# A ring of three weight buffers instead of four, with x1row made on GpSimd, four PSUM accumulators and a two-part h2row

## The chip, the cores and the metric

The kernel runs on all 8 cores of one Trainium2 chip. Every core runs the same program on its own 1024 of the 8192 rows and reads the whole weight matrix; the cores exchange nothing. The time of a run is that of the slowest core, in device microseconds (us).

## The reference

```python
def _layernorm(x, axis=-1, eps=1e-5):
    m = jnp.mean(x, axis=axis, keepdims=True)
    v = jnp.var(x, axis=axis, keepdims=True)
    return (x - m) / jnp.sqrt(v + eps)
...
def _L0_attn_ref(x):            # x: (1, 8192, 4096)
    b, c, l = x.shape
    q = jnp.transpose(x, (2, 0, 1))
    scores = jnp.einsum('lnc,lmc->lnm', q, q) / scale
    prob = jax.nn.softmax(scores, axis=-1)
    msg = jnp.einsum('lnm,lmc->lnc', prob, q)
    return x + jnp.transpose(msg, (1, 2, 0))

def _L0_ffn_ref(x, weight, bias, kk, aa):
    w_b = aa * jnp.tanh(kk * weight)
    y = jnp.einsum('bsi,oi->bso', x, w_b)
    return y + bias
...
x = x + _L0_attn_ref(_layernorm(x, axis=-1))
x = x + _L0_ffn_ref(_layernorm(x, axis=-1), L0_ffn_weight, L0_ffn_bias, L0_ffn_kk, L0_ffn_aa)
```

The batch is 1, so the softmax runs over one element and is 1: the attention part returns twice its input. The first line is therefore x1 = x + 2 * layernorm(x), one scale and one shift per row (`a1`, `b1` in the kernel). The second layernorm of x1 is again a scale and a shift of x per row (`s2`, `b2`). What is left is one product of 8192 x 4096 by 4096 x 4096 with tanh of the weights, plus bias and x1.

## The kernel before

A core has 8 row tiles of 128 rows (index t) and 8 column strips of 512 output columns (index j). A group p is one (j, t) pair; the groups run strip by strip, all eight t within a strip. One group is 32 matmuls of 128x512 (index c over 4096 inputs) into one PSUM accumulator `pp`.

Each engine has its program written out in order, with semaphores between them.

- **SyncE** loads x tile t (2 MB) into `xA` or `xB` in turn. From t = 2 it first waits for both `h2row` halves (`s_acth`) and `x1row` (`s_ax1`) of tile t - 2, which read that buffer.
- **VectorE**, for each t: mean and variance of x (8 `bn_stats`), then Newton steps for the two inverse square roots, then the row scales in `sc` (`s_stats`). Within the same loop, and after it, it finishes groups (`evac_group`): it adds bias to the loaded `zcols` (a 128x512 piece of x1), then adds the PSUM result into the one buffer `outfin` (`s_ev`); the store of group p - 1 must have landed (`s_out`).
- **ScalarE**, for each t: two tanh pieces, then the first half of the normalised row tile (`h2row`, bf16) and its DMA transpose into `h2T`, one tanh piece, the second half and its transpose, then `x1row` (fp32, 128x4096), then one tanh piece. Thus 32 of the 128 tanh pieces (strips 0 and 1) are made beside the row tiles; call this the row stage. The other 96 (strips 2 to 7) follow in one run.
- A tanh piece is 1/16 of a strip: 256 input rows by 512 columns, 512 KB of fp32 weights, loaded by ScalarE's own queue into a slot of the ring `wraw` and turned into bf16 in `wbt`, which holds two strips. The first piece of strip j (from j = 2) waits until TensorE has finished strip j - 2 (`s_mm`).
- **TensorE** waits for `h2T` of its row tile, for a free PSUM buffer (`s_ev`), and for tanh pieces: one by one in strips 0 and 1, the whole strip from strip 2 on.
- **GpSimd** issues the store of `x1row` to the scratch tensor `zscr` (2 MB), the loads of `zcols` back from it, and the output stores.

Which weight transfer is issued where is set by two lines in `w_tanh`, which run behind tanh piece i:

```python
k = wi["dma"]
if k < NWSUB and k <= i + WRING - 2:
    scalar.wait_ge(s_tanh, max(0, k - WRING + 1))
    w_dma(scalar, k)
```

`wi["dma"]` starts at `WRING`, since that many transfers are issued at the very start.

## Time and profile before

| | us |
|---|---|
| median of 2 runs | 661.45 (659.15 to 663.75) |
| the profiled execution | 662.57 |
| its span on the slowest core (core 1) | 661.0 |
| spans of the eight cores | 644.1 to 661.0 |
| TensorE busy in that span | 463.4 (70%) |
| ScalarE busy | 209.2 (32%) |
| VectorE busy | 166.9 (25%) |
| GpSimd busy | 74.4 (11%) |

The profile is of one execution on its slowest core. Its first 256 us or so are the row stage, in which TensorE has little to do; after that TensorE runs almost without a gap. Busy time of GpSimd here is the issuing of its DMAs.

### The profile page before, as it was taken

The numbers are of one execution on the slowest core, as the hardware profiler recorded it, in microseconds if no ns is written. First come the engines' busy times: TensorE is split into PE (matmuls) and PEld (weight loads), VectorE is DVE, ScalarE is ACT, GpSimd is POOL, SyncE is SP. The second block draws the span as 40 slices with busy tenths as digits, with TensorE's granted clock in tenths as the row PEclk, the third lists the DMA queues.
The fourth block names the chain that finished last, engine by engine and source line by source line (L and its number), as shares of the span: only waits on it lengthen the run. The fifth ranks groups of instructions, "written<-read, shape, count | busy, mean of one in ns | idle before, by whom it ended". The sixth has DMA issues, their size and how long they took to land.

```text
span 661.0 us, 6535 instructions; the slowest of 8 cores (644.1 to 661.0 us)
## 1 busy us (share of the span) xinstructions
PE 463.4 (70%) x2048; PEld 202.1 (31%) x2048; DVE 166.9 (25%) x440; ACT 209.2 (32%) x153; POOL 74.4 (11%) x140
## 2 busy tenths in 40 slices
PE   0003201086050554999999999998999999999997
PEld 0000000032020121444444444443444444444443
DVE  0570632066061502122121212112221211221121
ACT  2043625326271540322434233232423324330000
POOL 0000000000000011111111101111111111111110
PEclk9999999998575776999999999999999999999999
DMA  5659898897989885688888698888858867972211
GB/s 195 218 102 320 208 323 274 219 324 197 342 215 320 247 227 173 205 229 236 234 257 243 189 234 236 218 188 254 260 186 255 260 224 211 269 205 80 81 63 63
DMA packets 82113, 145.13 MB, mean 220 GB/s; under 512 B 38048, under 2 KB 38048, under 8 KB 80032
## 3 DMA queue, kind: packets, MB, share of 16 engines
q10 hardware_dynamic: 68096, 75.51, 40.2%
q0 software_dynamic: 11392, 50.34, 25.4%
q1 hardware_dynamic: 2592, 18.88, 9.4%
q8 instruction: 17, 0.28, 0.2%
q14 instruction: 16, 0.13, 0.1%
HBM read 102.76 MB, written 33.55 MB: 206 GB/s over the span
## 4 chain that ended last, share of the span: by engine, by line
PE 50%; DMA 31%; DVE 6%; ACT 5%; issue 4%; ACTq 4%; DVEq 1%; POOL 0%; SPq 0%; POOLq 0%
PE pp L268 50%; DMA h2T<-h2row 11%; DMA out<-outfin 9%; DMA zcols<-zscr 6%; DMA xA<-x 3%; ACT h2row L241 2%; DVE st L155 2%; DMA wraw<-wt 2%; ACTq L244 2%; DVE outfin L138 1%; ACT x1row L248 1%; ACTq L236 1%; ACT h2row L234 1%; ACTq L196 1%; DVE tq L121 1%
## 5 line engine op out<-in xcount | busy, mean ns | idle before, releaser
L268 PE MATMUL pp<-wbt,h2T 128*128 128x512 bf16 x2048 | 463.4, 389 | 192.8 <-ACT wbt L211 74.8
L268 PEld LDWEIGHTS pp<-wbt,h2T 128*128 128x128 bf16 x2048 | 202.1, 99 | 453.6 <-issue 224.6
L211 ACT ACTIVATE wbt<-wraw,kkv 128x1024 bf16<-128x1024 f32 x128 | 145.1, 1145 | 313.2 <-DMA wraw<-wt 184.8
L138 DVE TENSOR_TENSOR outfin<-pp,zcols 128x512 f32<-128x512 f32 x64 | 44.3, 692 | 279.3 <-DMA out<-outfin 172.0
L133 DVE TENSOR_TENSOR zcols<-zcols,bias_oc 128x512 f32<-128x512 f32 x64 | 44.1, 689 | 136.8 <-DMA zcols<-zscr 136.7
L289 POOL DMA_DIRECT2D out<-outfin x64 | 34.8, 544 | 349.3 <-DVE outfin L138 340.8
L282 POOL DMA_DIRECT2D zcols<-zscr x64 | 35.0, 547 | 1.3 <-issue 1.2
L307 POOL DMA_DIRECT2D zscr<-x1row x8 | 4.4, 552 | 232.7 <-ACT x1row L248 232.7
L155 DVE BATCH_NORM_STATS2 st<-xA 128x6 f32<-128x512 f32 x32 | 19.4, 677 | 42.2 <-DMA xA<-x 42.2
L155 DVE BATCH_NORM_STATS2 st<-xB 128x6 f32<-128x512 f32 x32 | 19.4, 679 | 14.1 <-DMA xB<-x 14.1
L234 ACT ACTIVATE h2row<-xA,sc 128x2048 bf16<-128x2048 f32 x4 | 8.4, 2090 | 37.8 <-DVE sc L186 37.8
L248 ACT ACTIVATE x1row<-xA,sc 128x4096 f32<-128x4096 f32 x4 | 15.2, 3800 | 7.9 <-issue 7.9
L248 ACT ACTIVATE x1row<-xB,sc 128x4096 f32<-128x4096 f32 x4 | 15.2, 3800 | 7.8 <-issue 7.8
L241 ACT ACTIVATE h2row<-xB,sc 128x2048 bf16<-128x2048 f32 x4 | 8.4, 2093 | 3.6 <-DMA h2T<-h2row 3.6
L241 ACT ACTIVATE h2row<-xA,sc 128x2048 bf16<-128x2048 f32 x4 | 8.4, 2093 | 3.5 <-DMA h2T<-h2row 3.5
L234 ACT ACTIVATE h2row<-xB,sc 128x2048 bf16<-128x2048 f32 x4 | 8.3, 2085 | 1.4 <-DVE sc L186 1.4
L123 DVE SCALAR_TENSOR_TENSOR rr<-tq,rr 128x1 f32<-128x1 f32 x48 | 7.7, 160 | 3.9 <-issue 0.3
L119 DVE TENSOR_TENSOR tq<-rr 128x1 f32<-128x1 f32 x48 | 7.7, 159 | 3.6
L121 DVE TENSOR_SCALAR tq<-tq,tt 128x1 f32<-128x1 f32 x32 | 6.8, 214 | 2.5
L211 ACT ACT_TABLE_LOAD x1 | 1.3, 1283 | 8.6 <-DMA aav<-aa 8.6
L121 DVE TENSOR_SCALAR tq<-tq,t 128x1 f32<-128x1 f32 x16 | 3.4, 214 | 1.2
L157 DVE BATCH_NORM_AGGREGATE mv<-st 128x2 f32<-128x48 f32 x8 | 3.0, 372 | 0.6
(16 smaller groups left out, 16.8 us busy)
## 6 DMA issues: line engine op xcount, KB each, us to landing
wraw<-wt ACTq DMA_DIRECT2D x128, 512.0 KB, 6.2
zscr<-x1row POOLq DMA_DIRECT2D x8, 2048.0 KB, 16.4
zcols<-zscr POOLq DMA_DIRECT2D x64, 256.0 KB, 6.4
out<-outfin POOLq DMA_DIRECT2D x64, 256.0 KB, 4.6
xA<-x SPq DMA_DIRECT2D x4, 2048.0 KB, 16.7
xB<-x SPq DMA_DIRECT2D x4, 2048.0 KB, 17.0
bias_oc<-bias SPq DMA_DIRECT2D x8, 256.0 KB, 9.5
h2T<-h2row ACTq DMA_TRANSPOSE x16, 4.4
```

The lines of the kernel that those rows point to most:

```text
L121: vector.tensor_scalar(w, q, t_ap, -0.5, ALU.mult, ALU.mult)
L133: vector.tensor_add(zsl, zsl, bias_oc[:, (j % 2) * OW:(j % 2 + 1) * OW])
L138: vector.tensor_add(outfin[:, :], pps[p % 2][:, :], zsl).then_inc(s_ev, 1)
L155: vector.bn_stats(st6[:, 6 * k:6 * k + 6], xb[:, 512 * k:512 * (k + 1)])
L211: scalar.activation(wbt[:, (j % 2) * NC * OW + sd * 1024:(j % 2) * NC * OW + (sd + 1) * 1024], wraw[:, (i % WRING) * 1024:(i % WRING) * 10 ...
L234: scalar.activation(h2row[:, :], xb[:, 0:2048], AF.Identity, bias=b2[:, 0:1], scale=s2[:, 0:1]).then_inc(s_acth, 1)
L241: scalar.activation(h2row[:, :], xb[:, 2048:4096], AF.Identity, bias=b2[:, 0:1], scale=s2[:, 0:1]).then_inc(s_acth, 1)
L244: scalar.dma_start_transpose(out=h2T3[:, 16:32, t * 128:(t + 1) * 128], in_=h2row[:, :]).then_inc(s_h2T, 16)
L248: scalar.activation(x1row[:, :], xb[:, :], AF.Identity, bias=b1[:, 0:1], scale=a1[:, 0:1]).then_inc(s_ax1, 1)
L268: mm = tensor.matmul(pps[p % 2][:, :], h2T[:, c * rows + t * 128:c * rows + (t + 1) * 128], wbt[:, (j % 2) * NC * OW + c * OW:(j % 2) * NC ...
L282: gpsimd.dma_start(out=zcols[:, (p % 2) * OW:(p % 2 + 1) * OW], in_=zscr[t * 128:(t + 1) * 128, j * OW:(j + 1) * OW]).then_inc(s_zc[p % 2] ...
L289: gpsimd.dma_start(out=out[t * 128:(t + 1) * 128, j * OW:(j + 1) * OW], in_=outfin[:, :]).then_inc(s_out, 16)
```

## The change

It does five things. `WRING` goes from 4 to 3, so that the ring holds three weight pieces, and the two lines above then issue transfer i + 1 behind tanh piece i, where they issued i + 2. `h2row` gets room for both halves, and the wait of each half becomes one for the transpose of the same half of the row tile before. `x1row` is made by GpSimd with a `tensor_scalar`, ahead of its own store, and no longer by ScalarE. PSUM has four accumulators instead of two, so that group p waits for the evacuation of group p - 4. The Newton steps go from 4 and 2 to 3 and 1 per row tile.

```diff
--- before.py
+++ after.py
@@ -18,7 +18,7 @@
 OW = D // NJ
 NC = D // 128
 NSUB = 16
-WRING = 4
+WRING = 3
 EPS = 1e-5
 
 _CACHED = {}
@@ -54,7 +54,7 @@
         xA = ee(nc.sbuf_tensor("xA", [128, D], F32))
         xB = ee(nc.sbuf_tensor("xB", [128, D], F32))
         x1row = ee(nc.sbuf_tensor("x1row", [128, D], F32))
-        h2row = ee(nc.sbuf_tensor("h2row", [128, D // 2], BF16))
+        h2row = ee(nc.sbuf_tensor("h2row", [128, D], BF16))
         h2T = ee(nc.sbuf_tensor("h2T", [128, NC * rows], BF16))
         wraw = ee(nc.sbuf_tensor("wraw", [128, WRING * 1024], F32))
         wbt = ee(nc.sbuf_tensor("wbt", [128, 2 * NC * OW], BF16))
@@ -70,8 +70,7 @@
         rr = ee(nc.sbuf_tensor("rr", [128, 4], F32))
         sc = ee(nc.sbuf_tensor("sc", [128, 5 * nt], F32))
         tq = ee(nc.sbuf_tensor("tq", [128, 2], F32))
-        pp0 = ee(nc.psum_tensor("pp0", [128, OW], F32))
-        pp1 = ee(nc.psum_tensor("pp1", [128, OW], F32))
+        ppb = [ee(nc.psum_tensor(f"pp{i}", [128, OW], F32)) for i in range(4)]
         s_bc = ee(nc.semaphore("s_bc"))
         s_x = [ee(nc.semaphore("s_x0")), ee(nc.semaphore("s_x1"))]
         s_stats = ee(nc.semaphore("s_stats"))
@@ -89,7 +88,7 @@
         block = ee(nc.Block())
 
         xbufs = [xA, xB]
-        pps = [pp0, pp1]
+        pps = ppb
         h2T3 = h2T.ap().rearrange("p (c s) -> p c s", c=NC, s=rows)
 
         @block.sync
@@ -135,7 +134,7 @@
             if p >= 1:
                 vector.wait_ge(s_out, 16 * p)
             vector.drain()
-            vector.tensor_add(outfin[:, :], pps[p % 2][:, :], zsl).then_inc(s_ev, 1)
+            vector.tensor_add(outfin[:, :], pps[p % 4][:, :], zsl).then_inc(s_ev, 1)
 
         @block.vector
         def _(vector):
@@ -163,7 +162,7 @@
                 vector.reciprocal(rr[:, 0:1], t_ap)
                 vector.drain()
                 vector.tensor_scalar_min(rr[:, 0:1], rr[:, 0:1], 1.0)
-                r1s = newton(vector, (0, 1), t_ap, 4)
+                r1s = newton(vector, (0, 1), t_ap, 3)
                 r1 = rr[:, r1s:r1s + 1]
                 a1 = sc[:, 5 * t:5 * t + 1]; b1 = sc[:, 5 * t + 1:5 * t + 2]
                 s2 = sc[:, 5 * t + 2:5 * t + 3]; b2 = sc[:, 5 * t + 3:5 * t + 4]
@@ -179,7 +178,7 @@
                 vector.reciprocal(rr[:, 2:3], a1)
                 vector.drain()
                 vector.tensor_mul(rr[:, 2:3], rr[:, 2:3], r1)
-                r2s = newton(vector, (2, 3), t2[:, t:t + 1], 2)
+                r2s = newton(vector, (2, 3), t2[:, t:t + 1], 1)
                 r2 = rr[:, r2s:r2s + 1]
                 vector.drain()
                 vector.scalar_tensor_tensor(s2, a1, aav[:, 0:1], r2, ALU.mult, ALU.mult)
@@ -230,23 +229,21 @@
                 s2 = sc[:, 5 * t + 2:5 * t + 3]; b2 = sc[:, 5 * t + 3:5 * t + 4]
                 xb = xbufs[t % 2]
                 scalar.wait_ge(s_stats, t + 1)
-                scalar.wait_ge(s_h2T, 32 * t)
-                scalar.activation(h2row[:, :], xb[:, 0:2048], AF.Identity,
+                if t >= 1:
+                    scalar.wait_ge(s_h2T, 32 * (t - 1) + 16)
+                scalar.activation(h2row[:, 0:2048], xb[:, 0:2048], AF.Identity,
                                   bias=b2[:, 0:1], scale=s2[:, 0:1]).then_inc(s_acth, 1)
                 scalar.drain()
                 scalar.dma_start_transpose(out=h2T3[:, 0:16, t * 128:(t + 1) * 128],
-                                           in_=h2row[:, :]).then_inc(s_h2T, 16)
+                                           in_=h2row[:, 0:2048]).then_inc(s_h2T, 16)
                 w_tanh(scalar, 1)
-                scalar.wait_ge(s_h2T, 32 * t + 16)
-                scalar.activation(h2row[:, :], xb[:, 2048:4096], AF.Identity,
+                if t >= 1:
+                    scalar.wait_ge(s_h2T, 32 * t)
+                scalar.activation(h2row[:, 2048:4096], xb[:, 2048:4096], AF.Identity,
                                   bias=b2[:, 0:1], scale=s2[:, 0:1]).then_inc(s_acth, 1)
                 scalar.drain()
                 scalar.dma_start_transpose(out=h2T3[:, 16:32, t * 128:(t + 1) * 128],
-                                           in_=h2row[:, :]).then_inc(s_h2T, 16)
-                if t >= 1:
-                    scalar.wait_ge(s_zw, 16 * t)
-                scalar.activation(x1row[:, :], xb[:, :], AF.Identity,
-                                  bias=b1[:, 0:1], scale=a1[:, 0:1]).then_inc(s_ax1, 1)
+                                           in_=h2row[:, 2048:4096]).then_inc(s_h2T, 16)
                 w_tanh(scalar, 1)
             while wi["tanh"] < NWSUB:
                 w_tanh(scalar, 1)
@@ -255,8 +252,8 @@
         def _(tensor):
             for p, (j, t) in enumerate(G):
                 tensor.wait_ge(s_h2T, 32 * (t + 1))
-                if p >= 2:
-                    tensor.wait_ge(s_ev, p - 1)
+                if p >= 4:
+                    tensor.wait_ge(s_ev, p - 3)
                 last_tw = -1
                 for c in range(NC):
                     need = j * NSUB + c // 2 + 1
@@ -266,7 +263,7 @@
                     elif c == 0 and j >= 2:
                         tensor.wait_ge(s_tanh, NSUB * (j + 1))
                     mm = tensor.matmul(
-                        pps[p % 2][:, :],
+                        pps[p % 4][:, :],
                         h2T[:, c * rows + t * 128:c * rows + (t + 1) * 128],
                         wbt[:, (j % 2) * NC * OW + c * OW:(j % 2) * NC * OW + (c + 1) * OW],
                         start=(c == 0), stop=(c == NC - 1))
@@ -303,7 +300,13 @@
                     store(si); si += 1
 
             for t in range(nt):
-                gpsimd.wait_ge(s_ax1, t + 1)
+                a1 = sc[:, 5 * t:5 * t + 1]; b1 = sc[:, 5 * t + 1:5 * t + 2]
+                gpsimd.wait_ge(s_stats, t + 1)
+                if t >= 1:
+                    gpsimd.wait_ge(s_zw, 16 * t)
+                gpsimd.tensor_scalar(x1row[:, :], xbufs[t % 2][:, :], a1[:, 0:1], b1[:, 0:1],
+                                     ALU.mult, ALU.add).then_inc(s_ax1, 1)
+                gpsimd.drain()
                 gpsimd.dma_start(out=zscr[t * 128:(t + 1) * 128, :], in_=x1row[:, :]).then_inc(s_zw, 16)
                 emit_s(max(0, t - 2))
                 emit_z(max(0, t - 1))
```

ScalarE's program around the end of row tile 0 and the start of row tile 1. L211 is a tanh piece, L196 a weight transfer, L234 and L241 are the halves of `h2row`, L237 and L244 their transposes, L248 is `x1row`; `s_w0` to `s_w3` are the slots of the ring. Before:

```order
9 L244 DMA_TRANSPOSE h2T<-h2row 128x16x128
10 L248 ACTIVATE x1row<-xA,sc 128x4096
11 L211 ACTIVATE wbt<-wraw,kkv 128x1024 [waits s_w3]
12 L196 DMA wraw<-wt 128x2x512 [waits s_tanh]
13 L211 ACTIVATE wbt<-wraw,kkv 128x1024 [waits s_w0]
14 L196 DMA wraw<-wt 128x2x512 [waits s_tanh]
15 L211 ACTIVATE wbt<-wraw,kkv 128x1024 [waits s_w1]
16 L196 DMA wraw<-wt 128x2x512 [waits s_tanh]
17 L234 ACTIVATE h2row<-xB,sc 128x2048 [waits s_stats,s_h2T]
18 L237 DMA_TRANSPOSE h2T<-h2row 128x16x128
```

After (L210 is a tanh piece, L195 a weight transfer, L245 the second transpose):

```order
9 L245 DMA_TRANSPOSE h2T<-h2row 128x16x128
10 L210 ACTIVATE wbt<-wraw,kkv 128x1024 [waits s_w0]
11 L195 DMA wraw<-wt 128x2x512 [waits s_tanh]
12 L210 ACTIVATE wbt<-wraw,kkv 128x1024 [waits s_w1]
13 L195 DMA wraw<-wt 128x2x512 [waits s_tanh]
14 L210 ACTIVATE wbt<-wraw,kkv 128x1024 [waits s_w2]
15 L195 DMA wraw<-wt 128x2x512 [waits s_tanh]
16 L234 ACTIVATE h2row<-xB,sc 128x2048 [waits s_stats,s_h2T]
17 L237 DMA_TRANSPOSE h2T<-h2row 128x16x128
```

`x1row` is gone from the row, and where slot `s_w3` followed `s_w2` the ring now comes round to `s_w0`: each tanh piece waits for the transfer that is issued directly behind the piece ahead of it.

ScalarE's program where the run of 96 pieces begins (strip 2), before:

```order
102 L211 ACTIVATE wbt<-wraw,kkv 128x1024 [waits s_w3]
103 L196 DMA wraw<-wt 128x2x512 [waits s_tanh]
104 L211 ACTIVATE wbt<-wraw,kkv 128x1024 [waits s_mm,s_w0]
105 L196 DMA wraw<-wt 128x2x512 [waits s_tanh]
106 L211 ACTIVATE wbt<-wraw,kkv 128x1024 [waits s_w1]
107 L196 DMA wraw<-wt 128x2x512 [waits s_tanh]
108 L211 ACTIVATE wbt<-wraw,kkv 128x1024 [waits s_w2]
109 L196 DMA wraw<-wt 128x2x512 [waits s_tanh]
```

After:

```order
94 L210 ACTIVATE wbt<-wraw,kkv 128x1024 [waits s_w1]
95 L195 DMA wraw<-wt 128x2x512 [waits s_tanh]
96 L210 ACTIVATE wbt<-wraw,kkv 128x1024 [waits s_mm,s_w2]
97 L195 DMA wraw<-wt 128x2x512 [waits s_tanh]
98 L210 ACTIVATE wbt<-wraw,kkv 128x1024 [waits s_w0]
99 L195 DMA wraw<-wt 128x2x512 [waits s_tanh]
100 L210 ACTIVATE wbt<-wraw,kkv 128x1024 [waits s_w1]
101 L195 DMA wraw<-wt 128x2x512 [waits s_tanh]
```

Pieces and transfers alternate as before, on three slots: the transfer between two pieces now belongs to the next piece, not to the one after the next.

GpSimd's program from row tile 2 to row tile 4, before:

```order
6 L282 DMA zcols<-zscr 128x512 [waits s_zw]
7 L307 DMA zscr<-x1row 128x4096 [waits s_ax1]
8 L289 DMA out<-outfin 128x512 [waits s_ev]
9 L282 DMA zcols<-zscr 128x512 [waits s_zw]
10 L307 DMA zscr<-x1row 128x4096 [waits s_ax1]
11 L289 DMA out<-outfin 128x512 [waits s_ev]
12 L282 DMA zcols<-zscr 128x512 [waits s_zw,s_ev]
```

After:

```order
9 L307 TENSOR_SCALAR x1row<-xA,sc 128x4096 [waits s_stats,s_zw]
10 L310 DMA zscr<-x1row 128x4096
11 L279 DMA zcols<-zscr 128x512 [waits s_zw]
12 L307 TENSOR_SCALAR x1row<-xB,sc 128x4096 [waits s_stats,s_zw]
13 L310 DMA zscr<-x1row 128x4096
14 L286 DMA out<-outfin 128x512 [waits s_ev]
15 L279 DMA zcols<-zscr 128x512 [waits s_zw]
16 L307 TENSOR_SCALAR x1row<-xA,sc 128x4096 [waits s_stats,s_zw]
17 L310 DMA zscr<-x1row 128x4096
```

The computation of `x1row` stands ahead of its store, and behind the output store and the `zcols` load of the row tile before it.

## Rows read from the trace of the kernel before

**Rows 1.** The page of the slowest core: its span
```profile
span 661.0 us, 6535 instructions; the slowest of 8 cores (644.1 to 661.0 us)
```

**Rows 2.** Chain that ended last, from 440 us: start, duration, what
```profile
448.83 207.37 PE pp L268 x960
...
657.67 0.54 POOL out L289
```

**Rows 3.** Waits from 300 us on: total us, times, longest
```profile
ACT wbt L211 <- DMA wraw<-wt: 163.7, 65, 6.9
...
ACT wbt L211 <- PE pp L268: 32.2, 5, 9.4
...
PE pp L268 <- DVE outfin L138: 3.0, 2, 2.6
```

**Rows 4.** ScalarE timeline, third to fourth strip: start us, duration us
```profile
315.45 0.37 ACTq L196 DMA_DIRECT2D wraw<-wt  x1
321.01 1.15 ACT L211 ACTIVATE wbt<-wraw,kkv 128x1024 bf16<-128x1024 f32 x1 [4.49 <-PE pp L268]
...
326.21 1.15 ACT L211 ACTIVATE wbt<-wraw,kkv 128x1024 bf16<-128x1024 f32 x1 [3.01 <-DMA wraw<-wt]
326.28 0.37 ACTq L196 DMA_DIRECT2D wraw<-wt  x1
...
376.27 1.15 ACT L211 ACTIVATE wbt<-wraw,kkv 128x1024 bf16<-128x1024 f32 x1 [6.48 <-PE pp L268]
```

**Rows 5.** Tile wraw, 300 to 590 us: landing of its 83 transfers
```profile
DMA to landing us min/median/max: 4.3/6.2/10.1
```

**Rows 6.** Tile wraw, 182.3 to 188 us: one transfer alone
```profile
DMA to landing us min/median/max: 3.8/3.8/3.8
```

**Rows 7.** Core 3, tile wraw, 374.8 us: first transfer of a strip
```profile
DMA to landing us min/median/max: 3.4/3.4/3.4
```

**Rows 8.** DMA issues, 590 us to the end: median us to landing
```profile
out<-outfin POOLq DMA_DIRECT2D x10, 256.0 KB, 2.4
```

**Rows 9.** Stretches: busy us of each engine, granted clock, DMA share, GB/s
```profile
105.00:155.00 50.00, 20.06 (x75) 7.44 (x76) 13.77 (x48) 18.53 (x12) 2.70 (x5) 1.00 0.92 286
256.00:260.00 4.00, 3.21 (x8) 1.17 (x9) 1.14 (x2) 0.00 (x0) 1.09 (x2) 0.50 0.26 77
314.00:376.00 62.00, 62.00 (x289) 28.13 (x288) 12.02 (x19) 20.49 (x18) 9.82 (x18) 1.00 0.81 239
```

**Rows 10.** TensorE timeline from 230 us
```profile
256.79 13.56 PE L268 MATMUL pp<-wbt,h2T 128*128 128x512 bf16 x54 [11.92 <-DVE outfin L138]
```

**Rows 11.** ScalarE timeline, row tile 1 to row tile 2
```profile
74.26 3.80 ACT L248 ACTIVATE x1row<-xB,sc 128x4096 f32<-128x4096 f32 x1 [1.92 <-issue]
...
77.97 3.41 ACT L211 ACTIVATE wbt<-wraw,kkv 128x1024 bf16<-128x1024 f32 x3
...
83.43 11.47 ACTq L237 DMA_TRANSPOSE h2T<-h2row  x1
...
97.01 2.09 ACT L241 ACTIVATE h2row<-xA,sc 128x2048 bf16<-128x2048 f32 x1 [0.86 <-DMA h2T<-h2row]
```

**Rows 12.** Tile wraw, 80.2 us: one transfer behind x and zscr
```profile
DMA to landing us min/median/max: 14.8/14.8/14.8
```

**Rows 13.** Tile h2row, whole run: duration ns min/median/max; landing
```profile
L237 ACTq DMA_TRANSPOSE h2T<-h2row x8: 2082/11384/13157, 38.3 to 227.6; - x8
L244 ACTq DMA_TRANSPOSE h2T<-h2row x8: 1756/1792/1867, 45.0 to 238.4; - x8
...
DMA to landing us min/median/max: 4.4/4.4/15.2
```

**Rows 14.** Tile x1row, whole run: the landing of its 8 stores
```profile
DMA to landing us min/median/max: 9.3/16.4/17.3
```

**Rows 15.** The page, part 5: groups of instructions
```profile
L155 DVE BATCH_NORM_STATS2 st<-xA 128x6 f32<-128x512 f32 x32 | 19.4, 677 | 42.2 <-DMA xA<-x 42.2
...
L248 ACT ACTIVATE x1row<-xA,sc 128x4096 f32<-128x4096 f32 x4 | 15.2, 3800 | 7.9 <-issue 7.9
```


## The prediction

> **What bounds the kernel now.** I read the chain that ended last first, because it says which engine the end hangs on. TensorE runs 960 matmuls in one piece up to the last evacuation [rows 2]: 207.37 us for 30 groups, 6.91 us for one, 55.3 us for a strip of eight. The waits from 300 us on agree: TensorE lost 3.0 us to VectorE there and nothing that the view lists to ScalarE [rows 3]. So from about 266 us to the end the time is seven strips of matmuls; the first pieces of strips 3 and 4 start 55.26 us apart [rows 4], which puts the end of strip 0 at 321.01 - 55.26 = 265.75 us. The same rows show who is next in line: ScalarE waited 163.7 us for weights in 65 pieces, against 32.2 us for TensorE to free a strip [rows 3]. Five waits of 32.2 us in all are the whole slack of the weight stream, some 6 us in 55. Ahead of that lies the row stage, with TensorE busy 20 us of 50 and the DMA engines 92% busy [rows 9].
>
> **The ring of three** is the part that decides. How many weight transfers are in flight is what the reader should take from the order of the instructions. Before, transfer i + 2 is issued behind tanh piece i, so while ScalarE waits for i + 1 two are in flight. After, transfer i + 1 is issued behind piece i, and piece i + 1 waits for just that one. Nothing hides its landing time any more: one piece costs the landing plus two small steps. A transfer issued at 326.28 stands 0.07 us behind its piece's start at 326.21 [rows 4]; I take the same again between landing and the next piece, 0.14 us together. The 1.15 us of the tanh itself run beside the next transfer.
>
> The landing of a lone transfer in the run of 96 pieces is not in the trace of before, so it is bounded. From above: 6.2 us, the median with two in flight [rows 5], which shared the engines and so would be too much. From below: 3.8 us for one alone between two transposes on this core [rows 6], and 3.4 us for the first of a strip on core 3 [rows 7]. In the run it also meets the `zcols` loads and output stores, two pieces of 256 KB for each group, or 16 for the 16 weight pieces of a strip. An output store alone lands in 2.4 us [rows 8]; 256 KB more cost 3.8 - 2.4 = 1.4 us. One such piece for each weight transfer, met perhaps a third of the time, adds 0.4 us. I take 4.2 us, hence 4.34 us for a piece, near the lone rows because the DMA engines will be less loaded than their 0.81 of before [rows 9]. The ends kept for the range are 3.8 (3.95 for a piece) and 5.0 (5.1).
>
> A strip's 16 pieces then take 69.4 us where its matmuls take 55.3. TensorE, which waits for a whole strip of pieces from strip 2 on, is no longer the bound; it idles some 14 us for every strip. The point from which this decides is 55.3 / 16 = 3.46 us for a piece, a landing of 3.32 us, below every one of the three rows.
>
> The Trainium skill, page "DMA: Bandwidth & Descriptors", section "Latency and other measured facts", says that lighter HBM load makes the fixed cost of a DMA smaller. Whether it matters here depends on where 3.8 and 3.4 us go when all eight cores ask for less; a landing of 3.4 us throughout would make a piece 3.54 us and the whole 76 us shorter than by my value. It is the first rival below.
>
> **The row stage.** Its end matters as the point P at which TensorE finishes strip 0, because the first piece of strip 2 waits for that. Four edits bear on it.
>
> *PSUM of four.* The second transpose of row tile 7 was issued at 238.4 [rows 13] and lands 4.4 us later, at 242.8. Yet the last group of strip 0 started at 256.79, released by VectorE's evacuation [rows 10]. With four accumulators it needs evacuation 3, done an iteration of VectorE's loop earlier. The group took 265.75 - 256.79 = 9.0 us, its first 4 us at a granted clock of 0.50, the lower level of 1.2 GHz, after 11.9 us of idleness [rows 9, 10]. So P becomes 242.8 + 9.0 = 251.8 instead of 265.75 if ScalarE keeps its pace: a gain of 14 us. Later in the run the edit gives nothing, as only 3.0 us of such waits are left [rows 3].
>
> *x1row.* ScalarE loses 3.8 us for each row tile [rows 11, 15]. But those 3.8 us were cover: the weight transfers issued beside them landed in that time, and three tanh pieces followed without a wait [rows 11]. From the end of the second transpose to the next `h2row` it was 81.3 - 74.26 = 7.0 us. Now there are three pieces, with two full landings between them. The first of these stands behind the load of x that SyncE issues when `h2row` and `x1row` are done. A weight transfer behind x and the store of `zscr` landed only after 14.8 us [rows 12]; with `x1row` made earlier the two big transfers overlap less, and one of 2 MB alone took 9.3 us [rows 14]. So: 9 + 3.8 + three tanh at 1.14 = 16.2 us, which is 9 us more. Against it, the first transpose of a row tile blocked ScalarE for 11.4 us in the median and for 2.1 at the least [rows 13]. I take that block for a wait for the same traffic, so what is now waited for ahead of it is no longer waited for in it: 2 to 9 us back, and another 0.9 for the wait of the second half that the larger `h2row` removes [rows 11]. Net between -2 and +5 us for each of seven row tiles, so -10 to +35 us; I take +1 for each, 7 us, as the DMA engines at 92% [rows 9] have the same bytes to move and leave little room either way. P = 259.
>
> *GpSimd as the maker of x1row* appears nowhere in the trace. From below 3.8 us as on ScalarE, or less: a gain isn't excluded, as `x1row` can start beside `h2row`. From above, twice VectorE's 8 x 0.677 = 5.4 us for a row of 4096 [rows 15], 10.8 us. What is queued behind it on GpSimd is its own store, then an output store and a `zcols` load. It waits for the previous store to land, 16.4 us in the median [rows 14]; 10.8 + 16.4 = 27.2 us is just the 27 us between two row tiles (`h2row` halves of seven tiles in the same place: L237 from 38.3 to 227.6, 189.3 / 7 [rows 13]). I take 6 us, nearer to the two engines' own times, and hidden. The Trainium skill, "GPSIMD Engine Reference", section "When to use GPSIMD", speaks against such a move: elementwise work belongs on VectorE, GpSimd being about twice slower for two inputs but roughly at line rate for one. No row here shows either; by line rate it stays hidden, by the factor of two it would be the 10.8 us of the third rival.
>
> *Newton steps.* Two fewer, each three small instructions and their drains, some 0.75 us together, so 1.5 us off each row tile's statistics on VectorE. After the first row tile ScalarE rarely waits for them longer than that. Cost and gain: nothing within my precision, and inside the rounding of P.
>
> **The sum.** P 259.0; first piece of strip 2, already loaded, 1.15; 95 further pieces at 4.34, 412.3; the last strip on TensorE 55.3, plus 2.0 since it starts at the lower clock after a gap, as the group in rows 10 did (9.0 against 6.91); from the last matmul (448.83 + 207.37 = 656.2) to the end of the span 4.8 [rows 1, 2]. Span 734.6, own time with the 1.6 us between 661.0 and 662.57 736.2. The profiled execution lay 1.1 us above the median of 661.45, so I forecast **735 us**, 11% slower.
>
> **Rivals.**
> 1. *The weights stay hidden*, the one on the other side, at 3.46 us for a piece or less. Then seven strips follow P without a gap: 251.8 + 7 x 55.3 + 4.8 + 1.6 = 645 us, 2.4% faster, since the gain of PSUM is kept. For it: 3.4 us on core 3. Against: that was one transfer at the start of a strip, this core shows 4.3 at the least in its 83 [rows 5], and the slowest core counts. 4%. Between it and the forecast lie pieces of 3.5 to 3.9 us, 655 to 692 us: 7%.
> 2. *The landing stays long*, since it comes from latency and from the other cores' traffic and not from the second transfer: 5.1 to 5.6 us for a piece, 95 x 5.2 = 494, 818 us. For it: with two in flight the median was 6.2 at 0.81 of the DMA engines' time, less than saturated. Against: 3.8 alone. 13%.
> 3. *The row stage grows.* Both serial landings of a row tile, not one, fall behind 2 MB transfers (14.8 us each), or GpSimd at 10.8 us becomes its pace: +10 us for each of seven tiles, P 329, 805 us. For it: rows 12. Against: after the first wait the big transfers have landed. 12%.
> 4. *The change doesn't thin out the queue as I read it*, and two transfers stay in flight: the pace is (55.3 - 6) / 16 = 3.1 us as before and the time is that of rival 1. The order shows the ring of three with one transfer between two pieces, so I add nothing for it.
>
> **How the numbers follow.** The forecast with its own spread (pieces of 3.95 to 5.1 us, P 242 to 285) has the remaining 64%. The range takes in the low end, 3.95 with P 251 (690 us), and at the top 5.1 with P 275, or rivals 2 and 3 in part: 690 to 825 us. About what a measurement of this kernel can tell from no change is 2%, so 648 to 675 us is "same". Rival 1 gives 3% faster and 1% same; of the 7% between I count 4% as same. Faster 0.03, same 0.05, slower 0.92.
>
> **What would show it.** In the timeline of ScalarE from strip 2 on, pieces some 4.3 us apart, evenly, each released by the weight DMA, with a median landing near 4.2 us in place of 6.2; TensorE idle some 14 us ahead of each strip from the second on, released by the tanh piece; no ScalarE wait for TensorE after the first. The DMA engines' busy share in a strip falls from 0.81 to about 0.65. In the row stage: the last group of strip 0 right behind its transpose, the first transposes shorter than 11 us, waits for weights ahead of `h2row`. I am wrong if the pieces stand 55.3 us to 16, if the landing stays at 5 or more, or if strip 0 ends far from 259 us.

## The result and the profile after

The changed kernel took 794.97 us in the median (788.27 to 814.63, 11 runs) against 659.86 us for the kernel before in the same sessions. The ratio is 1.201, 95% interval 1.197 to 1.206: 20% slower. Medians and ranges here are of all executions; ratios, and what is worked out from them, leave out those in which a die or a core ran some per cent longer than usual, as happens now and then with any of these kernels. The profiled execution took 805.84 us, 11 us over the median. The steps below are read from its slowest core, core 3 with 804.3 us; the next one, core 2, took 792.6 us and stands for the median better, so its numbers, or those of all eight cores, are given beside those of core 3 where they differ.

The page of the changed kernel: span, busy time, and TensorE's share and granted clock in 40 slices.

```profile
span 804.3 us, 6444 instructions; the slowest of 8 cores (769.6 to 804.3 us)
...
PE 474.5 (59%) x2048; PEld 204.8 (25%) x2048; DVE 156.7 (19%) x392; ACT 180.1 (22%) x145; POOL 105.9 (13%) x148
...
PE   0001211183404469954994999399529955993997
...
PEclk9999999997757779986998899699859996997999
```

TensorE does the same 2048 matmuls in 474.5 us where it took 463.4, but its run of nines is broken by a dip in each strip, and the granted clock drops in the same slices. The chain that ended last shows why (start, duration, what):

```profile
287.71 9.09 PE pp L265 x32
297.01 4.46 DMA wraw<-wt
301.62 4.16 DMA wraw<-wt
...
737.71 3.36 DMA wraw<-wt
...
742.45 57.06 PE pp L265 x256
```

Before, 207.37 us of this chain's last stretch were one run of 960 matmuls [rows 2]. Now TensorE has it only for the last group of strip 0 and the last strip; the 440 us between are the landings of 95 weight transfers, one behind the other. The waits from 300 us on (total us, times, longest) answer to [rows 3]:

```profile
ACT wbt L210 <- DMA wraw<-wt: 335.2, 95, 6.4
...
PE pp L265 <- ACT wbt L210: 101.2, 6, 24.5
```

ScalarE's waits for weights have doubled from 163.7 us, it no longer waits for TensorE, and TensorE waits six times for a strip's tanh pieces, 12.3 to 24.5 us each (84.9 to 95.1 us in all on the other cores). ScalarE's timeline across the start of strip 5 shows that each piece waits for its own transfer, at a pace that changes:

```profile
510.44 1.15 ACT L210 ACTIVATE wbt<-wraw,kkv 128x1024 bf16<-128x1024 f32 x1 [3.46 <-DMA wraw<-wt]
510.51 0.37 ACTq L195 DMA_DIRECT2D wraw<-wt  x1
513.94 1.15 ACT L210 ACTIVATE wbt<-wraw,kkv 128x1024 bf16<-128x1024 f32 x1 [2.36 <-DMA wraw<-wt]
...
534.14 1.15 ACT L210 ACTIVATE wbt<-wraw,kkv 128x1024 bf16<-128x1024 f32 x1 [4.72 <-DMA wraw<-wt]
...
541.01 1.15 ACT L210 ACTIVATE wbt<-wraw,kkv 128x1024 bf16<-128x1024 f32 x1 [5.72 <-DMA wraw<-wt]
```

and TensorE's beside it:

```profile
515.23 29.94 PE L265 MATMUL pp<-wbt,h2T 128*128 128x512 bf16 x126 [13.59 <-ACT wbt L210]
```

From the later part of TensorE's 13.6 us of idleness the landings are short, and they stay so into its run, until its first group is evacuated at 525.10 us. Once `zcols` loads and output stores run again, the landings grow. The tile `wraw` in the quiet stretch (508 to 526 us), beside the groups of the strip before (455 to 508 us), and beside those of this strip (534 to 570 us), min/median/max:

```profile
DMA to landing us min/median/max: 3.3/3.4/3.5
```

```profile
DMA to landing us min/median/max: 3.6/4.6/5.9
```

```profile
DMA to landing us min/median/max: 6.5/6.7/7.0
```

The last stretch is the worst of this core, and nothing in the trace says why: its strip 5 took 5.17 us for a piece, its other strips 4.4 to 4.9.

From the first piece of strip 2 (296.94 us) to the last of strip 7 (741.16) it is 444.2 us, 4.68 us for each of 95 pieces; on the seven other cores it is 4.50 to 4.58. The DMA engines were less loaded for it, as the row for 490 to 570 us says (last figures: clock, DMA share, GB/s), against 0.81 in [rows 9]:

```profile
490.00:570.00 80.00, 66.41 (x296) 29.45 (x295) 12.19 (x18) 18.37 (x16) 10.22 (x19) 0.91 0.57 164
```

In the row stage the last group of strip 0 now stands directly behind its transpose (11.06 us idle, released by `h2T`), as it should with four accumulators:

```profile
287.71 32.60 PE L265 MATMUL pp<-wbt,h2T 128*128 128x512 bf16 x141 [11.06 <-DMA h2T<-h2row]
```

but that transpose comes late, and the transposes have changed places. Tile `h2row` (duration ns min/median/max) against [rows 13]:

```profile
L237 ACTq DMA_TRANSPOSE h2T<-h2row x8: 1987/2036/7955, 35.0 to 276.7; - x8
L245 ACTq DMA_TRANSPOSE h2T<-h2row x8: 3203/11002/16305, 40.5 to 282.0; - x8
...
DMA to landing us min/median/max: 4.3/7.6/37.5
```

Before, the first transpose of a row tile was held up (11.4 us) and the second was not (1.8). Now the first is free at 2.0 and the second is held for 11.0.

ScalarE's waits from its first to its last `h2row` (total us, times, longest) say what that costs. "issue" is time for which the view names no releaser; ahead of a tanh piece it is mostly the hold of a transpose. Before, 40 to 228 us, the holds were there and waits for weights were not:

```profile
ACT wbt L211 <- issue: 67.2, 7, 13.3
...
ACT wbt L211 <- DMA wraw<-wt: 0.8, 1, 0.8
```

After, 35 to 277 us, the weight waits have come on top, and the holds have not shrunk:

```profile
ACT wbt L210 <- DMA wraw<-wt: 100.6, 16, 21.6
ACT wbt L210 <- issue: 76.6, 12, 14.9
```

`x1row` itself costs GpSimd what it cost ScalarE:

```profile
118.47 3.98 POOL L307 TENSOR_SCALAR x1row<-xB,sc 128x4096 f32<-128x4096 f32 x1 [33.97 <-DVE sc L185]
123.20 0.58 POOL L310 DMA_DIRECT2D zscr<-x1row  x1 [0.74 <-issue]
```

Its store went out at 123.20 us; ScalarE had issued the second transpose of that row tile at 123.28 and was held there for 12.95 us:

```profile
117.94 2.04 ACTq L237 DMA_TRANSPOSE h2T<-h2row  x1
...
123.28 12.95 ACTq L245 DMA_TRANSPOSE h2T<-h2row  x1
```

What the DMA engines did from 124 to 136 us shows what held it (queue, packets, MB, share of the 16 engines). q1 is SyncE's queue with the load of x, issued at 123.34 us, q0 GpSimd's with the store, q10 ScalarE's own:

```profile
q1 hardware_dynamic: 142, 2.08, 58.9%
q0 software_dynamic: 120, 1.95, 37.9%
q10 hardware_dynamic: 110, 0.03, 1.1%
```

The two big transfers took 97% of the engines' time, and ScalarE's queue moved next to nothing until they were through.

### The profile page after: what moved, and what is told of

The parts are those of the page before. It is cut to its first block, busy times and chain, and to the rows that moved or that the text cites. A ratio compares the mean times of both kernels' runs of the same rounds, so it can differ in the third digit from the quotient of the medians.

```text
span 804.3 us, 6444 instructions; the slowest of 8 cores (769.6 to 804.3 us)
## 1 busy us (share of the span) xinstructions
PE 474.5 (59%) x2048; PEld 204.8 (25%) x2048; DVE 156.7 (19%) x392; ACT 180.1 (22%) x145; POOL 105.9 (13%) x148
## 4 chain that ended last, share of the span: by engine, by line
DMA 70%; ACTq 13%; PE 8%; issue 3%; ACT 3%; DVE 2%; DVEq 0%; SPq 0%; POOL 0%; POOLq 0%
DMA wraw<-wt 67%; PE pp L265 8%; ACTq L245 7%; ACTq L237 3%; DMA xA<-x 2%; ACTq L236 2%; DVE st L154 1%; ACT h2row L242 1%; ACT wbt L210 1%; ACTq L195 1%; DMA h2T<-h2row 1%; ACTq L244 1%; ACT h2row L234 1%; ACTq L209 0%; DVE tq L120 0%
## 5 line engine op out<-in xcount | busy, mean ns | idle before, releaser
L265 PE MATMUL pp<-wbt,h2T 128*128 128x512 bf16 x2048 | 474.5, 396 | 325.0 <-ACT wbt L210 172.8
L265 PEld LDWEIGHTS pp<-wbt,h2T 128*128 128x128 bf16 x2048 | 204.8, 101 | 594.2 <-issue 371.8
L210 ACT ACTIVATE wbt<-wraw,kkv 128x1024 bf16<-128x1024 f32 x128 | 146.8, 1148 | 528.4 <-DMA wraw<-wt 439.3
L307 POOL TENSOR_SCALAR x1row<-xB,sc 128x4096 f32<-128x4096 f32 x4 | 15.5, 3865 | 87.4 <-DVE sc L185 62.7
L307 POOL TENSOR_SCALAR x1row<-xA,sc 128x4096 f32<-128x4096 f32 x4 | 15.6, 3912 | 75.0 <-DVE sc L185 50.5
L234 ACT ACTIVATE h2row<-xA,sc 128x2048 bf16<-128x2048 f32 x4 | 8.3, 2088 | 25.6 <-DVE sc L185 25.6
L234 ACT ACTIVATE h2row<-xB,sc 128x2048 bf16<-128x2048 f32 x4 | 8.3, 2078 | 0.0
L122 DVE SCALAR_TENSOR_TENSOR rr<-tq,rr 128x1 f32<-128x1 f32 x32 | 5.1, 160 | 2.9 <-issue 0.5
L118 DVE TENSOR_TENSOR tq<-rr 128x1 f32<-128x1 f32 x32 | 5.1, 160 | 2.7 <-issue 0.4
L120 DVE TENSOR_SCALAR tq<-tq,tt 128x1 f32<-128x1 f32 x24 | 5.1, 214 | 2.2 <-issue 0.4
L184 DVE SCALAR_TENSOR_TENSOR sc<-sc,aav,rr 128x1 f32<-128x1 f32 x8 | 1.8, 220 | 0.7
```

Of the source, the lines that this page charges most:

```text
L210: scalar.activation(wbt[:, (j % 2) * NC * OW + sd * 1024:(j % 2) * NC * OW + (sd + 1) * 1024], wraw[:, (i % WRING) * 1024:(i % WRING) * 10 ...
L234: scalar.activation(h2row[:, 0:2048], xb[:, 0:2048], AF.Identity, bias=b2[:, 0:1], scale=s2[:, 0:1]).then_inc(s_acth, 1)
L265: mm = tensor.matmul(pps[p % 4][:, :], h2T[:, c * rows + t * 128:c * rows + (t + 1) * 128], wbt[:, (j % 2) * NC * OW + c * OW:(j % 2) * NC ...
L307: gpsimd.tensor_scalar(x1row[:, :], xbufs[t % 2][:, :], a1[:, 0:1], b1[:, 0:1], ALU.mult, ALU.add).then_inc(s_ax1, 1)
```

## The experiments

Two theories stood at the start. **A**: the loss is the number of weight transfers in flight. **B**: it is the slots of the ring or `x1row` on GpSimd.

**One in flight, nothing else.**

```diff
-                if k < NWSUB and k <= i + WRING - 2:
+                if k < NWSUB and k <= i + WRING - 3:
```

> The kernel before with one edit: the ring keeps its four slots, but transfer i + 1 is issued behind tanh piece i instead of i + 2, so one transfer is in flight where there were two. Theory A, the number in flight: one piece costs its own landing, 4.6 to 4.7 us as in the changed kernel (444 us for 95 pieces), and most of the loss is here: strip 0 ends near 275 to 290 us with the old PSUM waits, total 780 to 800 us. Theory B, the loss comes from the slots of the ring or from x1row on GpSimd: a ring of four with x1row on ScalarE stays within 2% of 660 us.

794.75 us (791.57 to 805.23), ratio 1.208 (1.196 to 1.219). One number in one line gives a loss as large as that of the whole change. That the two are equal is chance: the change also holds a gain and a second loss of about the same size, as the runs below show. Its pieces of strips 2 to 7 run from 295.37 to 726.84, 4.54 us each, and strip 0 ends 30 us later than before:

```profile
295.37 1.15 ACT L211 ACTIVATE wbt<-wraw,kkv 128x1024 bf16<-128x1024 f32 x1 [20.50 <-PE pp L268]
```

Both transposes of its row tiles are free:

```profile
L237 ACTq DMA_TRANSPOSE h2T<-h2row x8: 1988/2034/2857, 37.6 to 261.5; - x8
L244 ACTq DMA_TRANSPOSE h2T<-h2row x8: 1837/1872/1901, 44.2 to 268.1; - x8
```

The waits from 40 to 262 us show where the time went:

```profile
ACT wbt L211 <- DMA wraw<-wt: 99.1, 12, 14.4
...
ACT wbt L211 <- issue: 16.2, 7, 3.0
```

In six of the seven row tiles one weight transfer now lands behind the 2 MB transfers, and ScalarE waits 13.2 to 14.4 us for it where it used to be held in the first transpose; a second wait, 0.9 to 1.9 us in five of them, is what `x1row` doesn't cover of the other landing. So the hold on the first transpose was indeed a wait for the same traffic, but what came cost more than what went: 98 us more for weights, 51 us less in holds and 15 us less for the row scales. The last first-half transpose was issued at 261.5 us against 227.6 [rows 13], 34 us over seven row tiles, 4.8 each.

**Two in flight on three slots.**

```diff
 WRING = 3
-                if k < NWSUB and k <= i + WRING - 2:
+                if k < NWSUB and k <= i + WRING - 1:
```

> The changed kernel with one edit: three slots as they are, but transfer i + 2 is issued behind tanh piece i (its slot was read by piece i - 1, which has ended), and so two are in flight again. Theory A: the pieces keep up with TensorE, strips 55.3 us apart, and the PSUM gain is left: 640 to 650 us. Theory B, three slots are too few or GpSimd's x1row disturbs the row stage: above 680 us.

685.96 us (670.6 to 698.48), ratio 1.021 (1.009 to 1.032). By the ratios, two in flight take back 119 us of 133, and yet the time is 24 us or more above the 640 to 650 of theory A: something else in the change costs. Both theories hold a part.

**Four accumulators alone.** The PSUM lines of the change, applied to the kernel before.

```diff
-        pp0 = ee(nc.psum_tensor("pp0", [128, OW], F32))
-        pp1 = ee(nc.psum_tensor("pp1", [128, OW], F32))
+        ppb = [ee(nc.psum_tensor(f"pp{i}", [128, OW], F32)) for i in range(4)]
...
-                if p >= 2:
-                    tensor.wait_ge(s_ev, p - 1)
+                if p >= 4:
+                    tensor.wait_ge(s_ev, p - 3)
```

> The kernel before with four PSUM accumulators and nothing else. My reading of the row stage: strip 0 ends right behind the last transpose, 12 to 14 us earlier, total 645 to 650 us. Rival: the weight pieces of strip 2, with some 6 us of slack in a strip, become the bound once TensorE starts earlier, or the evacuations behind it do, and the gain is under 5 us, 655 us or more.

646.57 us (645.08 to 649.29), ratio 0.979 (0.973 to 0.984). Strip 0 ended at 254.75 us, 11 us earlier than the 265.75 of before, and the span fell by 14.8, from 661.0 to 646.2; 3.0 of the rest are the waits of [rows 3], which are gone:

```profile
254.75 1.15 ACT L210 ACTIVATE wbt<-wraw,kkv 128x1024 bf16<-128x1024 f32 x1 [7.61 <-PE pp L267]
```

**x1row on GpSimd alone.** The x1row lines of the change, applied to the kernel before.

```diff
-                scalar.activation(x1row[:, :], xb[:, :], AF.Identity,
-                                  bias=b1[:, 0:1], scale=a1[:, 0:1]).then_inc(s_ax1, 1)
...
+                gpsimd.wait_ge(s_stats, t + 1)
+                if t >= 1:
+                    gpsimd.wait_ge(s_zw, 16 * t)
+                gpsimd.tensor_scalar(x1row[:, :], xbufs[t % 2][:, :], a1[:, 0:1], b1[:, 0:1],
+                                     ALU.mult, ALU.add).then_inc(s_ax1, 1)
+                gpsimd.drain()
```

> The kernel before with x1row made on GpSimd and nothing else. If the 31 us by which strip 0 of the changed kernel ended later came from this edit, strip 0 ends 15 us or more later and the total is 675 us or more. If they came from the weight waits, this edit takes 3.8 us of ScalarE from each row tile while the DMA engines keep the pace: 650 to 662 us.

701.26 us in the median of four. They scatter from 680.22 to 777.07, too widely for a ratio; the fastest is 3% over the 661.44 of before. Strip 0 ended at 308.5 us on the slowest core of the profiled run of 701.59 us, but at 267.74 on its core 1; what makes the cores differ so much is not shown. The second transposes are held, 8.4 to 11.3 us in the median on each of the eight cores:

```profile
L237 ACTq DMA_TRANSPOSE h2T<-h2row x8: 1953/2372/12261, 36.8 to 285.1; - x8
L244 ACTq DMA_TRANSPOSE h2T<-h2row x8: 3699/10814/17333, 43.5 to 292.4; - x8
```

Before they took 1.79 us in the median, and the first ones 11.4. In all ScalarE lost more, to holds and to weights, than the 67.2 and 0.8 us of before (36 to 286 us):

```profile
ACT wbt L211 <- issue: 118.4, 15, 17.5
ACT wbt L211 <- DMA wraw<-wt: 46.3, 8, 17.3
```

From this came theory **C**: made early, `x1row` lets its 2 MB store, and the next x load, start before the second transpose, which then waits behind them on ScalarE's queue with everything that follows. Its rival, **D**: GpSimd's computation itself disturbs others.

**The store waits for the transposes.**

```diff
+                gpsimd.wait_ge(s_h2T, 32 * (t + 1))
                 gpsimd.dma_start(out=zscr[t * 128:(t + 1) * 128, :], in_=x1row[:, :]).then_inc(s_zw, 16)
```

> The kernel before with x1row on GpSimd, whose store to zscr now waits until both transposes of the same row tile have landed; x1row itself is still computed early. Theory C, the early 2 MB transfers stand in front of the transposes that ScalarE issues: the second transposes, 10.8 us in the median with x1row on GpSimd against 1.8 before, come back to 2 us unless the x load (free to start once x1row is read early) blocks them alone, and the total falls from about 700 to 655 to 665 us; 670 to 690 if the x load is half of it. Theory D, GpSimd's computation itself disturbs VectorE or the DMA issue: no change, 680 to 700 us.

658.27 us, ratio 0.993 (0.989 to 0.996). Theory C: a wait added takes the loss away, 22 us against the fastest of the four runs above. The tile `h2row`, and the store's landing (tile `x1row`), 16.4 us before [rows 14]:

```profile
L237 ACTq DMA_TRANSPOSE h2T<-h2row x8: 1808/5226/7617, 38.1 to 227.7; - x8
L244 ACTq DMA_TRANSPOSE h2T<-h2row x8: 1702/7718/8322, 44.8 to 237.2; - x8
```

```profile
DMA to landing us min/median/max: 7.9/9.5/10.6
```

The two 2 MB transfers of a row tile now follow each other, each holding one transpose for 5 to 8 us, where they used to run together. The two medians add up to 12.9 us, those of before to 13.2, and the scatter over the cores is gone (648.4 to 655.3 us).

**x1row itself waits.**

```diff
-                gpsimd.wait_ge(s_stats, t + 1)
+                gpsimd.wait_ge(s_h2T, 32 * (t + 1))
```

> The kernel before with x1row on GpSimd, but the whole computation of x1row waits until both transposes of its row tile have landed, so both the store of zscr and the next x load start after them as before. Theory C: second transposes at 2 us, total 650 to 662 us. Theory D: still 680 us or more, as the same instruction runs on the same engine.

668.21 us, ratio 1.010 (1.007 to 1.013), 6 us over the range of C and far under that of D. The second transposes are free again, so the mechanism is C's, D is out:

```profile
L237 ACTq DMA_TRANSPOSE h2T<-h2row x8: 2077/9813/12964, 37.9 to 239.3; - x8
L244 ACTq DMA_TRANSPOSE h2T<-h2row x8: 1782/1844/3241, 44.9 to 247.3; - x8
```

My price was off: store and x load now start only when the second transpose has landed, and not beside it. The first store was issued at 55.4 us and the eighth at 256.5, against 51.3 and 244.7 before.

**What lengthens a lone landing.**

```diff
+                n = 16 if 2 <= j <= 6 else 128
-                gpsimd.dma_start(out=out[t * 128:(t + 1) * 128, j * OW:(j + 1) * OW],
-                                 in_=outfin[:, :]).then_inc(s_out, 16)
+                gpsimd.dma_start(out=out[t * 128:t * 128 + n, j * OW:(j + 1) * OW],
+                                 in_=outfin[0:n, :]).then_inc(s_out, 16)
```

The `zcols` load is cut to n rows in the same way.

> The changed kernel, in which the zcols loads and output stores of strips 2 to 6 move 16 of 128 rows only; most of the output of those strips is left out. It measures the disputed price, what the other DMAs of the core add to the landing of a lone weight transfer. Theory E, they are what lifts it from 3.4 to 4.5 us and more: median landing of strips 2 to 6 is 3.4 to 3.6 us, a piece 3.5 to 3.7, total 685 to 710 us. Rival F, the other cores' weight reads lift it: the median stays above 4.1 us and the total above 740 us.

756.66 us. The weight transfers of 380 to 640 us in the changed kernel, and then in this one (count, size, median us to landing):

```profile
wraw<-wt ACTq DMA_DIRECT2D x55, 512.0 KB, 4.6
```

```profile
wraw<-wt ACTq DMA_DIRECT2D x66, 512.0 KB, 3.6
```

The median falls to 3.6 as theory E had it, but the mean doesn't fall as far: from 290.65 to 676.23 us it is 4.06 us for a piece, and the total is 47 us over E's 710. A part of that is the experiment's own: the pieces of strip 2 are loaded while the groups of strip 1 run, which still move all their bytes. These 16 took 4.86 us each, the other 79 3.90, where core 3 of the changed kernel has 4.89 and 4.63. So these transfers add 0.7 us to a piece on this core (0.5 to 0.7 on the others). The edit takes them out on all eight cores at once; how much of it is the core's own traffic and how much that of the others is not told apart.

**And without the matmuls.**

```diff
-                for c in range(NC):
+                for c in (range(NC) if not 2 <= j <= 6 else (0, NC - 1)):
```

> The kernel without most zcols and output traffic in strips 2 to 6, which also runs only 2 of the 32 matmuls of each group in those strips (most of their product is left out). It asks what keeps a lone landing at 3.6 us in the median and 3.9 in the mean when the core's other DMAs are gone. If TensorE's reading of SBUF does, the median falls to 3.4 and pieces stand 3.5 us apart, total under 715 us with the P of 291; if the weight reads of the other cores do, median and mean stay at 3.6 and 3.9, total within 10 us of 757.

736.69 us, between both. A piece takes 3.84 us (295.64 to 660.46), landings in the same stretch:

```profile
wraw<-wt ACTq DMA_DIRECT2D x71, 512.0 KB, 3.4
```

The median is at the 3.4 that stood for TensorE, the total is not. Again strip 2 met the whole traffic of strip 1, with 4.53 us for a piece; the other 79 took 3.70, so the matmuls add 0.2. This leaves about 0.2 us above 3.5 (the shortest landings and the steps). The weight reads of the seven other cores are the candidate that I know of, but 16 rows and 2 matmuls of each group are also left; no run here isolates any of them, and it stays open.

**One in flight with four accumulators.** Both one-part edits above together.

> The kernel before with two edits of the change, one transfer in flight and four PSUM accumulators. With one in flight alone strip 0 ended at 295.4 us, its last group 16 us late behind the evacuations; the transposes of tile 7 landed near 272.5. So strip 0 should end near 282 us and the total be 779 to 785 us. The changed kernel (795 us) would then be this plus what x1row on GpSimd costs beside one in flight, 10 to 15 us. Rival: the weight pieces alone set everything, PSUM gives nothing, 790 us or more.

787.61 us (780.48 to 795.8), ratio 1.184 (1.179 to 1.189). Strip 0 ends at 272.5 to 283.3 us on the eight cores, against 285.5 to 295.4 with one in flight alone. The PSUM gain is there, 15 us by the ratios; 1.184 of 660 is 781 us, inside what I expected. The changed kernel ended strip 0 at 278.6 to 296.9 us, and its ratio of 1.201 is 11 us more: that is the price of the early `x1row` beside one in flight, as I had expected, and it differs from core to core (0.2 us on core 4, 20 on core 0).

**Three in flight.** The kernel before with four accumulators, the fewer Newton steps and `k <= i + WRING - 1` on four slots.

> The kernel before with four PSUM accumulators, the fewer Newton steps and transfer i + 3 issued behind piece i on four slots, x1row on ScalarE. If two in flight already keep up with TensorE, a third gives nothing: 643 to 648 us. If some strips wait for weights on the slower cores, or the row stage's tanh pieces gain, 638 us or less; if a third transfer only lengthens the transposes' block, 650 us or more.

654.8 us, ratio 0.992 (0.989 to 0.994): 8 us worse than two in flight. The weight transfers of 300 to 600 us in this kernel and in the one with four accumulators alone:

```profile
wraw<-wt ACTq DMA_DIRECT2D x77, 512.0 KB, 6.7
```

```profile
wraw<-wt ACTq DMA_DIRECT2D x78, 512.0 KB, 5.8
```

The third only lengthens the landings. It lengthens the holds too: the first transposes took 12.1 to 13.4 us in the median on the eight cores, against 9.8 to 11.9 with two in flight. So strip 0 ended at 250.4 to 257.5 us (six cores, the records of two are incomplete) where it had ended at 237.5 to 254.8, some 3 us later on the slowest core and more on the others, and strip 1 took 56.9 instead of 55.3 us.

**Two edits of the change undone.**

```diff
-                if k < NWSUB and k <= i + WRING - 2:
+                if k < NWSUB and k <= i + WRING - 1:
...
+                scalar.activation(x1row[:, :], xb[:, :], AF.Identity,
+                                  bias=b1[:, 0:1], scale=a1[:, 0:1]).then_inc(s_ax1, 1)
```

> The changed kernel with two edits undone: two transfers in flight (on three slots) and x1row on ScalarE again. What is left of the change is four PSUM accumulators, the two-part h2row, three slots and fewer Newton steps. If those other three parts are worth nothing it equals the kernel with four accumulators alone, 645 to 648 us; the larger h2row removes 0.9 us of waiting in each row tile, so 640 us is possible; three slots being too few would show as 655 us or more.

646.2 us, ratio 0.977 (0.968 to 0.986), the same as four accumulators alone. Three slots, the larger `h2row` and the Newton steps together are worth nothing here, in either direction.

**The change repaired.** The changed kernel with the issue rule of two in flight and the wait ahead of the store.

> The changed kernel with two lines changed: transfer i + 2 is issued behind piece i (three slots), and the store of x1row waits until both transposes of its row tile have landed. If my two causes are complete (a single transfer in flight, early 2 MB transfers ahead of the transposes), it keeps the PSUM gain: 640 to 650 us, like the kernel with four accumulators alone. If the three slots or the early x load still cost something beside the other edits, 655 us or more.

634.72 us (633.53 to 636.62), ratio 0.961 (0.958 to 0.964): 3.9% faster than before, 12 us better than four accumulators alone, and 5 us under the range that I gave. Strip 0 ends at 243.67 us:

```profile
243.67 1.15 ACT L210 ACTIVATE wbt<-wraw,kkv 128x1024 bf16<-128x1024 f32 x1 [10.41 <-PE pp L265]
```

```profile
L237 ACTq DMA_TRANSPOSE h2T<-h2row x8: 1857/5982/7047, 35.8 to 221.9; - x8
L245 ACTq DMA_TRANSPOSE h2T<-h2row x8: 1712/7722/9460, 41.1 to 230.3; - x8
```

So `x1row` on GpSimd is a gain of its own once its store is held back: 10 us by the ratios, against the run before this one with `x1row` on ScalarE. That I had not expected.

## Why the prediction was right, and where its sizes were off

**What decides** was named rightly: the number of weight transfers in flight and not the slots, a piece's cost being its own landing. One in flight alone gives 1.208, and two on three slots take most of it back. TensorE idles ahead of each strip (16.9 us on average on this core, 14 to 16 on the others, where I said 14), ScalarE waits for TensorE only at the first piece of strip 2, and the last strip costs what I gave it: from 741.16 us to the end of the span 63.1, in my sum 1.15 + 57.3 + 4.8 = 63.3.

**The piece was mis-sized**: 4.34 us forecast, 4.68 measured, 95 x 0.34 = 32 us; 4.56 and 21 us on core 2. The step that failed is "one such piece for each weight transfer, met perhaps a third of the time, adds 0.4 us". The `zcols` and output transfers add 0.7 us, the matmuls 0.2, and about 0.2 stay open: 1.1 us on top of 3.4, where I had put 0.4 on top of 3.8. A base that was too high hid part of the miss, which is luck. The load is not spread evenly either: for some 15 us of each strip a landing is 3.4 us, and beside a running group up to 7.0. The two bounds of the landing, 3.8 and 5.0 us, held the 4.5 that follows from 4.68. A slip besides: a landing of 3.4 us throughout, a piece of 3.54, would not have been the first rival, which needs 3.46, but the 655 to 692 us beside it.

**The row stage was mis-sized**: P 259 forecast, 296.9 in the profile, 38 us (278.6 to 296.9 on the eight cores, five of them outside my 242 to 285). By my own sign, "if strip 0 ends far from 259 us", this part was wrong, and two steps of it failed. The serial landings: "what is now waited for ahead of it is no longer waited for in it", with which I netted them at +1 us a row tile within -2 to +5. One in flight alone cost 4.8, the upper end, as the one landing behind the 2 MB transfers took some 14 us and not 9. In the changed kernel nothing came back at all: 100.6 us of weight waits, and holds of 76.6 us where there were 67.2, as the hold went over to the second transpose. And `x1row`: "the two big transfers overlap less" was entered as a relief. Started earlier, they stand in front of the second transpose. By the ratios that cost 11 us with one in flight (1.201 against 1.184), with two 29 us (1.021 against 0.977). My third rival had the row stage growing from the weight waits or from a slow GpSimd; the weight waits it had right, at half its size. GpSimd took 3.9 us, nearer to the lower bound than my 6, and its speed was not the matter.

**The PSUM gain** was right: 14 us forecast, 11 of strip 0's end and 15 us of the median measured alone. **Newton steps, larger h2row, three slots**: nothing, as forecast.

**Rivals.** "The weights stay hidden" fell: pieces 4.68 us apart and not under 3.46. "The landing stays long" fell at 5.1 to 5.6, but its argument, that not all of the 6.2 us was the second transfer, holds: with one in flight 4.5 are left, not 3.8. The DMA engines' share fell to 0.57 where I had said 0.65.

The sum 735 became 795 by these two terms. On core 2 they are 21 us for the pieces and 36.6 for P (295.6): with the 734.6 of the forecast some 792 us, against a span of 792.6. On core 3 they are 32 + 38 = 70, against 804.3.

The Trainium skill, "DMA: Bandwidth & Descriptors", section "Latency and other measured facts", has the fixed cost fall with lighter HBM load. The lone landing of 3.4 us in the quiet stretches against 4.6 beside the core's groups agrees in direction; no run separates HBM from the DMA engines.

## What to carry to other kernels

Count transfers in flight, not slots: the rule that issues them decides, and a ring of three can hold two in flight if the slot's last reader has run. Nor are more always better: with a third in flight the kernel lost 8 us. With one in flight each piece costs a whole landing, and for a landing in a loaded stretch the quiet ones of a trace are only the floor. When work moves to an idle engine, ask what its earlier end sets free, and what is queued behind that: here a store that came early held up ScalarE, and a single wait turned the loss into a gain.

## What was not expected of the hardware

A DMA transpose issued beside a 2 MB load or store of another queue held its issuing engine: 2.0 us when free, 11.0 in the median and 16.3 at most in the changed kernel, while in the hold looked at above ScalarE's queue got 1.1% of the engines' time. Two 2 MB transfers one after the other landed in 9.5 and 9.7 us and held a transpose for 5 to 8 us; together the store landed in 16.4. GpSimd computed a scale and a shift of 128x4096 fp32 in 3.75 to 4.17 us in the changed kernel, as fast as ScalarE's 3.80.
